# Attention scores by one 128-row product per step, on block-diagonal keys built by DMA

### What does this kernel compute?

```python
def _dense_path(x, wq, wk, wv, wo, w1, w2, w3, attn_norm_w, ff_norm_w):
    b, s, d = x.shape
    hd = d // H                      # 128 // 16 = 8
    q = (x @ wq).reshape(b, s, H, hd)
    k = (x @ wk).reshape(b, s, H, hd)
    v = (x @ wv).reshape(b, s, H, hd)
    scores = jnp.einsum('bqhd,bkhd->bhqk', q, k) / np.sqrt(hd).astype(np.float32)
    causal = jnp.tril(jnp.ones((s, s), bool))
    scores = jnp.where(causal, scores, jnp.finfo(scores.dtype).min)
    attn = jax.nn.softmax(scores, axis=-1)
    o = jnp.einsum('bhqk,bkhd->bqhd', attn, v).reshape(b, s, d)
    h = x + rmsnorm(o @ wo, attn_norm_w)
    ffn = jax.nn.silu(h @ w1) * (h @ w3) @ w2
    return h + rmsnorm(ffn, ff_norm_w)
...
x = x + ffn(cond(x, ...), ...)
```

### Which lines change?

The `arrange` products and `arr` evictions are gone, and so is their selection matrix. The columns of wq and wk are put in another order when they are split into high and low parts, so that the heads of one group of four lie together. The sync engine's queue writes the high and low parts of queries and keys to DRAM and reads them back: queries with each part twice (`qa`, all 128 rows: 4 groups x 4 copies x 8 channels), keys into the diagonal blocks of `kd`, which is set to zero once. A step's four 32-row products of 128 columns become one 128-row product of 512 columns. Two constant tables are stored by row block, `pn` and `ms` share storage with `lk` and `pr`, and the table ORDER is a new one throughout.

```diff
-        | vr.0 turn_y.0 lg.0
-start.0 |
-xl.0    | q.0
-edges.0 | va.0 k.0 q_sb.0 k_sb.0
-pc.0    | arrange.0
-pr.0    | arr.0 arr.1 arrange.1
+        | lg.0 vr.0
+start.0 | turn_y.0
+edges.0 | q.0 k.0 q_sb.0 k_sb.0
+pc.0    |
+xl.0    |
+vp.0    | va.0
+pr.0    |
+tt.0    |
 sc.0    |
...
 s.0     |
-e0.0    |
-z0.0    | scores.0 exps.0 max.0 scores.1 max.1 exps.1
-z1.0    | scores.2 turn.0
...
+vv.0    | scores.0
+z0.0    |
+z1.0    |
+e0.0    | scores.1
+e1.0    |
+p0.0    | exps.0
+n0.0    | scores.2 max.0 turn.0
 n1.0    | scores.3
...
-        qk = sb("qk", [P, 4, 2, W], F32R)
+        qa = sb("qa", [P, HG, W], F32R)
+        kd = sb("kd", [P, 4, HG, W], F32R)
...
+        def by_group(x):
+            return x[:, 0:2 * P].rearrange("p (s g d r) -> p s g d r", s=2, g=4, d=HD)
+
+        def heads_of(x):
+            return x.rearrange("p (s g r d) -> p s g d r", s=2, g=4, r=HG)
...
-        sel_key = cb[:, o:o + 16 * P].rearrange("k (b y j) -> k b y j", b=GB, y=TY)
-        o += 16 * P
-        sel_qry = cb[:, o:o + 4 * 512].rearrange("k (b j) -> k b j", b=GB)
-        arr4 = arr[:, :].rearrange("k (s g j) -> k s g j", s=4, g=4)
+        sel_key = cb[:, o:o + TY * P].rearrange("k (y j) -> k y j", y=TY)
+        o += TY * P
+        sel_qry = cb[:, o:o + 512]
...
+        q_dram = nc.dram_tensor("q_dram", (4, 2, HD, HG, W), F32).ap()
+        k_dram = nc.dram_tensor("k_dram", (4, HD, 2, HG, W), F32).ap()
...
-            sp.dma_start(cb[:, :], cst_bf[:, 0:NCB]).then_inc(S["weights_in"], 16)
+
+            sp.dma_start(cb[:, 0:P + 512], cst_bf[:, 0:P + 512]).then_inc(S["weights_in"], 16)
+            for b in range(GB):
+                for width, to, at_ in ((TY * P, P + 512, P + 512), (512, P + 512 + TY * P, P + 512 + 16 * P)):
+                    sp.dma_start(cb[32 * b:32 * b + 32, to:to + width],
+                                 cst_bf[32 * b:32 * b + 32, at_ + b * width:at_ + (b + 1) * width]).then_inc(S["weights_in"], 16)
...
-            for k in range(2):
-                sp.dma_start(arr_in[k], cst_f[:, P + E * E + k * 8 * P:P + E * E + (k + 1) * 8 * P])\
-                    .then_inc(S["splits_in"], 16)
...
+                if ffn:
+                    f = n - 1
+                    for x, src in enumerate((qk_h, qk_l)):
+                        sp.wait_ge(S["qk_lo" if x else "qk_hi"], at(f, 2, 0))
+                        sp.dma_start(q_dram[:, x].rearrange("g d r t -> g (d r) t"), src[:, 0, :].bitcast(F32)).then_inc(S["q_out"], 16)
+                    for x, src in enumerate((qk_h, qk_l)):
+                        sp.wait_ge(S["qk_lo" if x else "qk_hi"], at(f, 2, 1))
+                        sp.dma_start(k_dram[:, :, x].rearrange("g d r t -> (g d) r t"), src[:, 1, :].bitcast(F32)).then_inc(S["k_out"], 16)
+
+                    sp.wait_ge(S["q_out"], 32 * (f + 1))
+                    for g in range(4):
+                        sp.dma_start(qa[32 * g:32 * g + 32, :, :].rearrange("p r t -> p (r t)").bitcast(F32),
+                                     q_dram[g].rearrange("x d r t -> (x d) (r t)").unsqueeze(1).to_broadcast([2 * HD, 2, HG * W]))\
+                            .then_inc(S["q_in"], 16)
+                    sp.wait_ge(S["k_out"], 32 * (f + 1))
+                    if n == 1:
+                        sp.wait_ge(S["kd_zero"], 1)
+                    for g in range(4):
+                        sp.dma_start(kd[32 * g:32 * g + 32, g, :, :].rearrange("p r t -> p (r t)").bitcast(F32),
+                                     k_dram[g].rearrange("d x r t -> (d x) (r t)").unsqueeze(0).to_broadcast([2, 2 * HD, HG * W]))\
+                            .then_inc(S["k_in"], 16)
...
-                elif what == "arrange":
-                    if u == 1:
-                        pe.wait_ge(S["qk_lo"], at(f, 2, 1))
-                    for s in range(2):
-                        bank = (4, 5)[s] if u % 2 == 0 else (7, 6)[s]
-                        if u == 0:
-                            pe.wait_ge(S["qk_hi"], at(f, 2, s))
-                            pe.wait_ge(S["lg_sb"], at(f, 1, 0))
-                            pe.wait_ge(S["va_sb"], at(f, GB, GB - 1))
-                            if first:
-                                pe.wait_ge(S["split_hi"], 3)
-                        elif u >= 2:
-                            pe.wait_ge(S["arrk_sb" if s else "arrq_sb"], at(f, 4, u - 2))
-                        mm(ps[:, bank, :], arr4[:, 2 * s, u, :], qk_h[:, s, :], stop=False)
-                        if u == 0:
-                            pe.wait_ge(S["qk_lo"], at(f, 2, s))
-                        mm(ps[:, bank, :], arr4[:, 2 * s + 1, u, :], qk_l[:, s, :], start=False).then_inc(S["arr_ps"], 1)
                 elif what == "scores":
                     b, r = divmod(u, 4)
                     if u < 2:
-                        pe.wait_ge(S["arrk_sb"], at(f, 4, 3))
-                        pe.wait_ge(S["arrq_sb"], at(f, 4, 3))
+                        pe.wait_ge(S["lg_sb"], at(f, 1, 0))
+                        pe.wait_ge(S["va_sb"], at(f, GB, GB - 1))
                     else:
                         pe.wait_ge(S["pa_sb"], at(f, 64, 4 * (u - 2) + 3))
                     mm(ps[:, 4 + u % 2, :], idb, causal, stop=False)
-                    for g in range(4):
-                        i = mm(ps[:, 4 + u % 2, g * P:(g + 1) * P], qk[32 * r:32 * r + 32, g, 0, b * P:(b + 1) * P],
-                               qk[32 * r:32 * r + 32, g, 1, b * P:(b + 1) * P], start=False,
-                               tile_position=(32 * r, 0))
-                    i.then_inc(S["s_ps"], 1)
+                    if u == 0:
+                        pe.wait_ge(S["q_in"], 64 * (f + 1))
+                        pe.wait_ge(S["k_in"], 64 * (f + 1))
+                    mm(ps[:, 4 + u % 2, :], qa[:, r, b * P:(b + 1) * P], kd[:, :, r, b * P:(b + 1) * P], start=False)\
+                        .then_inc(S["s_ps"], 1)
...
-                elif what == "arr":
-                    dve.wait_ge(S["arr_ps"], at(f, 8, 2 * u + 1))
-                    dve.tensor_copy(qk[:, u, 1, :], ps[:, 5 if u % 2 == 0 else 6, :]).then_inc(S["arrk_sb"], 1)
...
-                elif what == "arr":
-                    act.wait_ge(S["arr_ps"], at(f, 8, 2 * u))
-                    act.activation(qk[:, u, 0, :], ps[:, 4 if u % 2 == 0 else 7, :], ACT.Copy).then_inc(S["arrq_sb"], 1)
...
-                elif what == "xc" and first and t < 3:
-
-                    act.wait_ge(S["splits_in"], 48)
-                    if t < 2:
-                        sl = slice(t * NS // 2, (t + 1) * NS // 2)
-                        i = act.activation(hi_w[:, sl], stage[:, W:W + NS][:, sl], ACT.Copy)
-                    else:
-                        act.activation(arr[:, 0:8 * P], arr_in[0], ACT.Copy)
-                        i = act.activation(arr[:, 8 * P:], arr_in[1], ACT.Copy)
-                    i.then_inc(S["split_hi"], 1)
+                elif what == "xc" and first and t < 2:
+
+                    act.wait_ge(S["splits_in"], 16)
+                    if t == 0:
+                        act.activation(by_group(hi_w), heads_of(stage[:, W:W + 2 * P]), ACT.Copy)
+                    sl = slice(2 * P, NS // 2) if t == 0 else slice(NS // 2, NS)
+                    act.activation(hi_w[:, sl], stage[:, W:W + NS][:, sl], ACT.Copy).then_inc(S["split_hi"], 1)
...
+            pool.memset(kd[:, :, :, :].bitcast(F32), 0.0).then_inc(S["kd_zero"], 1)
...
+                        for s in range(2):
+                            x = slice(s * P, (s + 1) * P)
+                            pool.tensor_tensor(by_group(lo_w)[:, s], heads_of(stage[:, W:W + 2 * P])[:, s],
+                                               by_group(hi_w).bitcast(F32)[:, s], ALU.subtract)
```

More of the change, by code:

```diff
@@ L40 @@
 NR = P + E
-NCB = P + 512 + 16 * P + 4 * 512
+NCB = P + 512 + TY * P + 512
 VP = 32 + HD
+HG = 4
 def _cols(cols, widths):
@@ L69 @@
 ORDER = """
-        | vr.0 turn_y.0 lg.0
-start.0 |
-xl.0    | q.0
-edges.0 | va.0 k.0 q_sb.0 k_sb.0
-pc.0    | arrange.0
-pr.0    | arr.0 arr.1 arrange.1
+        | lg.0 vr.0
[6 more added lines that the diff above has]
+tt.0    |
 sc.0    |
-vp.0    |
-vv.0    | arrange.2
-tt.0    | arr.2 arrange.3 arr.3
 s.0     |
-e0.0    |
-z0.0    | scores.0 exps.0 max.0 scores.1 max.1 exps.1
-z1.0    | scores.2 turn.0
-e1.0    | pat.0
-p0.0    |
-n0.0    | max.2
@@ L87 @@
-n1.0    | scores.3
[L88 to L102, removed]
@@ L103 @@
-z1.1    |
[L104 to L108, removed]
-pt0.1   |
[L110 to L137, removed]
-vp.3    |
-pr.3    | g1.5 h3.6 g2.4 th.6 gw.5 g2.5
@@ new lines @@
+z1.0    |
[3 more added lines that the diff above has]
+n0.0    | scores.2 max.0 turn.0
+n1.0    | scores.3
+p1.0    | max.1 max.2 turn.1 choose.0
+pt0.0   | exps.1 max.3 pat.0 scores.4 exps.2 values.0 max.4
+ms.0    | values.1 inv.0 pat.1
+msg.0   |
+pt1.0   | turn.2
+mu.0    |
+xc.0    | scores.5 turn.3 values.2 exps.3 pat.2 max.5 scores.6
+pr.1    |
+pc.1    | exps.4 turn.4
```

(82 more changed lines are left out.)

### What did one profiled run look like?

How to read it: one execution, slowest core, us unless ns; L and a number is a source line. 1 busy time by engine, 2 the same in 40 slices (tenths; PEclk the granted TensorE clock), 3 DMA queues, 4 the chain that set the end, 5 groups by cost and what they waited for, 6 DMA issues and landing times. The chain is left out here.

```text
span 1050.4 us, 17082 instructions
## 1 busy us (share of the span) xinstructions
PE 896.3 (85%) x5950; PEld 641.5 (61%) x5950; DVE 693.7 (66%) x1547; ACT 514.3 (49%) x2001; POOL 152.6 (15%) x210
## 2 busy tenths in 40 slices
PE   6455898998979898998979898998989899798987
PEld 4232565766657565765658565766667666575655
DVE  5544766876677866776677766776678656775244
ACT  1231575345833576245843467245753367335642
POOL 0110001320024001310023000320014100230023
PEclk9766899997999889997999989997889978997589
DMA  7000040011200130011100120011200012001200
GB/s 303 1 1 20 21 81 2 11 41 2 81 12 1 41 81 2 11 41 1 82 1 12 41 66 17 11 31 11 81 1 12 21 1 82 1 2 21 82 1 10
DMA packets 41476, 35.12 MB, mean 33 GB/s; under 512 B 33968, under 2 KB 34352, under 8 KB 40112
## 3 DMA queue, kind: packets, MB, share of 16 engines
q1 hardware_dynamic: 41392, 34.05, 11.8%
HBM read 31.82 MB, written 2.23 MB: 32 GB/s over the span
## 5 line engine op out<-in xcount | busy, mean ns | idle before, releaser
L1073 ACT ACTIVATE pa<-ps,nmx 128x128 f32<-128x128 f32 x512 | 181.5, 381 | 46.6 <-DVE nmx L935 46.6
L935 DVE TENSOR_REDUCE nmx<-ps 128x4 f32<-128x512 f32 x128 | 86.0, 683 | 71.1 <-PE ps L417 68.3
L1095 ACT ACTIVATE pa<-ps 128x512 f32<-128x512 f32 x96 | 56.9, 594 | 128.7 <-PE ps L417 127.5
L1073 ACT ACTIVATION_READ_ACCUMULATOR pa<-ps,nmx 128x1 f32 x512 | 113.4, 222 | 0.0
L417 PEld LDWEIGHTS ps<-qk 32*128 32x128 f32 x512 | 81.5, 224 | 46.4 <-issue 46.4
L1080 ACT ACTIVATE pat<-ps 128x512 f32<-128x512 f32 x128 | 77.8, 608 | 54.4 <-PE ps L638 39.3
L638 PE MATMUL ps<-ident,pa 128*128 128x128 f32 x512 | 102.6, 335 | 1.0 <-ACT pat L1080 1.0
L1163 POOL TENSOR_TENSOR gg<-gg,gate_w 128x512 f32<-128x512 f32 x64 | 81.9, 1282 | 148.3 <-PE ps L417 118.8
L417 PE MATMUL ps<-qk 32*128 32x128 f32 x512 | 101.3, 325 | 0.0
L417 PE MATMUL ps<-yh,hi_w 128*128 128x512 f32 x144 | 71.2, 495 | 29.0 <-DVE pat L889 25.5
L800 DVE COPY_PREDICATED z<-is_ty,ps 128x256 f32<-128x256 uint8 x192 | 85.3, 444 | 16.1 <-issue 0.9
(11 more groups left out here) (159 smaller groups left out, 1620.5 us busy)
## 6 DMA issues: line engine op xcount, KB each, us to landing
gate_w<-gates_dram SPq DMA_DIRECT2D x8, 2048.0 KB, 7.6
xt<-xT_dram SPq DMA_DIRECT2D x8, 256.0 KB, 3.0
mb<-msk_dram SPq DMA_DIRECT2D x8, 256.0 KB, 3.1
ad<-adj_dram SPq DMA_DIRECT2D x8, 256.0 KB, 2.7
xn<-xN_dram SPq DMA_DIRECT2D x8, 256.0 KB, 3.4
out_dram<-hh SPq DMA_DIRECT2D x8, 256.0 KB, 2.2
gate_w<-splits_dram SPq DMA_DIRECT2D x1, 1664.0 KB, 13.2
cb<-cst_bf_dram SPq DMA_DIRECT2D x1, 1184.0 KB, 9.2
```

The source lines that it names most:

```text
L935: dve.tensor_reduce(nmx[:, u % 2, :], ps[:, 4 + u % 2, :].rearrange("p (g j) -> p g j", g=4), AX_X, ALU.max, negate=True).then_inc(S["nmx_ ...
L1073: act.activation(pa[:, u % 2, g, :], ps[:, 4 + u % 2, g * P:(g + 1) * P], ACT.Exp, bias=nmx[:, u % 2, g:g + 1], accum_out=sums[:, u // 4, ...
L1095: act.activation(th[:, u % 2, :], ps[:, tile_bank(("h1", u)), :], ACT.Tanh, scale=0.5)\
```

### What were the times without the change?

| what | before |
|---|---|
| median of three runs | 1059.82 us (1050.86 to 1065.53) |
| time of the profiled execution | 1052.36 us |
| its span | 1050.4 us |
| PE, busy | 896.3 us (85%) |
| DVE, busy | 693.7 us (66%) |
| ACT, busy | 514.3 us (49%) |
| DMA queue q1, share of 16 engines | 11.8% |
| mean granted clock of PE | 0.888 |
| in 340 to 460 us of the span: PE, DVE, ACT busy | 106.47, 85.81, 63.02 us |

### What was expected?

TensorE, busy 106 of about 120 us per iteration in fixed order, was taken as the bound. Gain 8.8 us less 4 us round trip: net 4.8 us x 8 = 38 us, so 1020 us, range 985 to 1052 us.

### What happened to the run time?

New time over old: 1.0992, so slower.

The change made the kernel slower by a tenth: 1159.82 us (median of four runs, 1156.92 to 1162.58) against 1056.03 us for the kernel before (four runs now, one more than in the table of before), a ratio of 1.0992 with a 95% interval of 1.0933 to 1.1051. The range of 985 to 1052 us didn't hold it, and the direction was wrong too. One of the four executions of the kernel with the key reads split, further down, took 1581.37 us, with TensorE's products some 1.4 to 1.8 times as long; its median of 1070.25 us is over all four, and the other three have a median of 1069.39 us.

The account below looks back on a forecast made before the run.

Parts of the forecast that it names:

- the price of the round trip: Between last key product and first score step: write 3 us, read 8 us, scores 4.5 us late; 4 us charged per iteration.
- the gain: TensorE's time saved by arranging products removed and score steps shortened: 8.8 us per iteration.
- the arranging products: 16 products per iteration removed from TensorE, 0.24 us each: 3.8 us.
- the score steps: In 16 steps, four 32-row products (0.59 us) become one of 0.24 us: about 5 us counted on the path.
- the small discount for work off the path: Score steps' saving of 5.6 or about 6.5 us counted as only about 5, since each step's maximum and exponentials stay.
- The way to the other side: Queued reads and writes land some 8 us later, clock stays low longer: 3 us more per iteration, 1084 us; slower by over 2%: 0.09.
- The rivals: Experiments' other explanations: round trip slow by bytes, chain and one queue; keys slow for their own reason; new order table costly.

### Why was the prediction wrong?

**The main cause.** The reads that bring the keys into the diagonal blocks had a factor of 2 as their outermost dimension and ran on 2 of the 16 DMA engines. TensorE waited for them in each of 8 iterations, 28.2 us on average (225.3 us in all). In one iteration, from 400.0 to 419.8 us, the DMA share was 0.12 at 51 GB/s, with two packets in flight, and nothing computed. With those reads alone split in two, the same bytes into the same places, the kernel took 1070.25 us instead of 1159.82: 1.6% slower than the kernel before instead of 9.9%. With the query reads given the outer 2 as well, it took 1286.53 us. The Trainium skill says this in "DMA: Bandwidth & Descriptors", section "Rules for kernel authors": an outermost dimension of fewer than 16, such as a leading broadcast of c copies, confines the whole transfer to at most c engines. By that rule the key reads have 2 engines, and the trace agrees with a share of 0.12 to 0.13, or 2 of 16.

**The step that failed: the price of the round trip.** The prediction put the writes at about 3 us and the reads of 2 MB at about 8 us, taken from a transfer of x (256 KB in 3.0 us) and the broadcast of the gates (2048 KB in 7.6 us). It had the scores start 4.5 us late, and charged 4 us per iteration. In the iteration read, the writes took 9.4 us until the first read was issued (383.42 to 392.82), the reads 27.1 us until the first score product started (392.82 to 419.94), and the scores started 28.6 us later than before: 37.5 us after the last key product instead of 8.9. For the writes it had counted 256 KB, the size of one, where four are issued, 1 MB in all, and had no row of a write. The transfers of x and of the gates ended in 128 rows, and neither had a small outermost dimension; the row shows bytes and a landing time, not the shape that gives it. The price can be read from the distance between the mask loads of successive iterations, which is the length of an iteration:

| kernel | us per iteration | change |
|---|---|---|
| before | 119.8 | |
| without round trips after the first | 111.4 | -8.4 |
| round trip, key reads and query writes split | 117.2 | +5.8 |
| round trip, key reads split | 122.4 | +5.2 |
| the change as made | 133.2 | +10.8 |

(The third column compares with the row above. Mask loads at 312.05 and 791.42 us before, four iterations apart; 212.96 and 878.79 after, five apart; 320.07 and 809.73 with the key reads split, 308.44 and 777.04 with the query writes split too, 324.18 and 769.78 without the later round trips, each four apart.) So the round trip cost 5.8 + 5.2 + 10.8 = 21.8 us instead of 4. Half of that, 10.8 us, comes from the key reads on 2 engines. Another 5.2 us went away with the query writes, whose outermost dimension was the 4 head groups: split into writes of 32 rows each, they took the kernel from 1070.25 to 1031.25 us, and the time from the first write to the first read from 9.4 to 5.3 us. I take this for the same cause with 4 in the place of 2: from 385.5 to 387.0 us of the change as made, while these writes were under way, the DMA share was 0.24. Of the 5.2 us, 2.9 are in the wait for the keys ((133.3 - 110.4) / 8); most of the rest is a shorter busy time of TensorE (770.9 us instead of 782.5 in all) at a higher mean clock (0.894 instead of 0.875).

The remaining 5.8 us are near the 4 that the prediction charged, but not by its reckoning. With the key reads and the query writes split, the first score product still starts 22.1 us after the last key product (343.92 to 366.06), 13.2 us later than before and not 4.5, and TensorE waits 13.8 us for it (110.4 / 8). Less than half of that wait reaches the length of the iteration. That 5.8 comes near 4 is luck: a trip that is longer than reckoned, and hidden better than reckoned.

**Near in size: the gain.** The prediction counted 3.8 us per iteration for the arranging products and 5 us for the score steps, 8.8 in all. With the round trips left out after the first iteration, an iteration is 8.4 us shorter than before, and the kernel took 998.16 us. The products did free the path, but that the two numbers are so close is partly luck. Busy times over four iterations, of the kernel before and of the one without the later round trips (the stretch, its length, busy us and instructions of PE, PEld, DVE, ACT and POOL, then the granted clock, the DMA share and the GB/s):

```profile
312.05:791.42 479.37, 428.57 (x2962) 311.05 (x2961) 342.24 (x764) 252.27 (x997) 72.27 (x100) 0.92 0.11 30
324.18:769.78 445.60, 374.82 (x2686) 263.98 (x2705) 322.73 (x748) 242.94 (x980) 73.62 (x100) 0.94 0.13 32
```

TensorE's busy time fell by 13.4 us per iteration (107.1 to 93.7), not 8.8, and its idle time grew by 5.0 us (12.7 to 17.7); as 19 product records are missing in the second line, both are rough. The prediction had neither. The clock had a part in the first: it was 0.94 instead of 0.92, and the 512 transposes of the exponentials, which the change leaves alone, took 302 ns each instead of 335. The second is in part TensorE's wait for the first network's softmax, 65.1 us in all instead of 40.6. How much of it the new order table brings wasn't separated, so the small discount for work off the path isn't tested by itself.

**The sum.** 21.8 - 8.4 = 13.4 us per iteration, which is 133.2 - 119.8 by the way the table is made; times 8 it is 107 us; measured were 103.8 us between the medians (1159.82 - 1056.03). The prediction had -4.8 x 8 = -38 us.

**The way to the other side was named too cheaply.** The prediction's counter-case was that the transfers land some 8 us later than reckoned and the clock stays low for longer, at 1084 us. The first half happened, by far more: in the iteration read, the first score product starts 37.5 us after the last key product's start, and 13 had been reckoned. The second half did not. The clock was at 0.50 of its full rate in the wait, where it costs nothing, and back at full from 428 us on, about 8 us after TensorE resumed at 419.9 us. Before, it stood at 0.50 from 481 to about 494 us, with TensorE busy throughout, after a pause of only 3.48 us. These are TensorE's two levels, 1.2 and 2.4 GHz. In these two iterations the longer wait wasn't followed by a longer slow stretch.

**The rivals.** The bytes of the round trip, its chain and its single queue are the same in the kernel with the key reads split, or larger, and that one was 89.6 us faster. Sending each row to two places isn't slow by itself: the query reads do that too, with the 2 inside, and land after 4.5 us. A fault of the new order table is ruled out as the cause of the loss, since the kernel with that table and no later round trips was 5% faster than before. Whether an order table that starts the scores later would hide more of the wait wasn't tried.

### What carries over to other kernels?

Before a transfer is priced by another's bytes per us, compare the outermost dimensions of both access patterns. One of 2 or 4 may leave most DMA engines idle, and issuing one transfer for each copy, or putting the broadcast factor inside where the row order allows it, costs no bytes. A DMA share that stands still at a small multiple of 1/16 while an engine waits (0.12 here) is the sign of it. Work taken off TensorE in exchange for a round trip through DRAM pays only if something independent fills the trip: here the fixed order put the score step at once behind it, and the key reads' split took 92.0 us off the wait and 92.1 us off the span.

### What did the runs show of the hardware that was not expected?

- Busy DMA engines need not be fast. With the key reads split in reads of 16 rows, the share was at its full value (1.05) from 374 to 378 us, at 133 GB/s. Two engines had moved 51 to 53 GB/s, so eight times the engines gave two and a half times the bytes. Stretches of the kernel with both splits show where it falls:

```profile
350.20:354.00 3.80, 1.90 (x32) 1.29 (x31) 1.43 (x7) 0.77 (x3) 0.33 (x2) 1.00 1.00 289
354.00:358.00 4.00, 0.00 (x0) 0.00 (x0) 3.47 (x10) 1.05 (x5) 0.00 (x0) 0.80 1.08 195
358.00:362.00 4.00, 0.00 (x0) 0.00 (x0) 1.38 (x5) 0.88 (x4) 0.00 (x0) 0.50 1.01 125
```

  In the first stretch the query reads (32 rows each) begin beside the last key writes, in the last only key reads (16 rows each) are under way, and the rate falls from 289 to 125 GB/s at a full share. The Trainium skill, "SBUF — State Buffer", section "Door 1: The DMA port swizzle", states that a transfer's bandwidth depends on how many of 16 SBUF ports its partitions reach, and by its table 16 neighbouring partitions reach 4. For 16 partitions it gives about 109 GB/s. The 125 to 133 GB/s here are above that, with reads to several groups of 16 rows in flight together; the rate is of that order, but no run here varied the rows alone, so the cause stays open.
- Issuing can become a wait. The sync engine's timeline of the kernel with the query reads turned round too:

```profile
425.71 12.13 SPq L422 DMA_DIRECT2D kd<-k_dram  x4
```

  With both groups of reads on 2 engines, the four issues of key reads took 12.13 us, against 2.53 us in the change as made. I take it that the sync engine was held up until transfers ahead had been worked off; no run tested that.
- With the DMA engines well used, issuing itself counts: with both splits, the eight query writes took about 3.95 us to issue and the reads began at once after the key writes' issues (350.20, against 349.55 + 0.60), so the landing of the query writes no longer held them up.
